# Cross attention written out: 33 steps in a row instead of two nested hardware loops, in a pre-norm decoder layer of 2048 tokens

## The chip, the core and the metric

The kernel runs on one core of one Trainium2 chip. The metric is the device time of one launch in microseconds, lower is better. Three runs of the kernel before gave a median of 3557.63 us (3551.98 to 3561.13).

## The reference

One decoder layer over 16 x 128 tokens of width 1024, all in float32:

```python
x = x + _L0_attn_ref(_layernorm(x, axis=-1), L0_attn_weight_qkv, L0_attn_weight_proj)
x = x + _L0_xattn_ref(_layernorm(x, axis=-1), ctx_4096, ctx_4096, ...)
x = x + _L0_ffn_ref(_layernorm(x, axis=-1), ...)
```

The change is in the second line. Cross attention projects the normed tokens to q and the context to k and v, mixes groups of four columns with the small `interference` matrices, and then attends with 16 heads in 4 channels each (64 pairs of head and channel, 16 columns wide), within one batch of 128 tokens:

```python
scores = jnp.einsum('bhqdm,bhkdm->bhqkm', qh, kh) / math.sqrt(dk)
weights = jax.nn.softmax(scores, axis=3)
out = jnp.einsum('bhqkm,bhkdm->bhqdm', weights, vh)
out = jnp.transpose(out, (0, 2, 1, 3, 4)).reshape(b, s, dm)
return out @ Wo.T + bo
```

## The kernel before

The kernel has four phases in a row: constants, self attention, cross attention (from about 2035 to 3213 us of the span), and the feed-forward part. Each phase writes a program for each of five queues: SP issues nearly all DMAs, TensorE (PE) multiplies, ScalarE (ACT), VectorE (DVE) and GpSimd (POOL) do the elementwise work. The order of the work is written out by hand for each engine; only semaphores tie them together, and each wait is for a count.

Cross attention takes the 2048 tokens in 4 blocks (`BLOCKS`) of 512 (4 tiles of 128), and each block in 8 groups g of 128 columns (8 slots, in 4 pairs). One step does two things at once: the projections (k, q, v) of group n, three units of 24 matmul passes, and the attention and output projection of the group before, m = n - 1. So there are 33 steps for 32 groups: step 0 has no attention, step 32 no projection. A step is described by a `Step` object, in which `n = b * 8 + g`. `norm=True` (g = 7) brings in the next block's load and moments, `cross=True` (g = 0 of the next block) stores the finished block and turns the normed tokens of the next.

A step of TensorE begins with `scores(0)`, the matmuls of line 1092. They wait for the stacks of keys and queries (`ca_kstack`, `ca_qstack`). The stacks go through DRAM: ScalarE makes `ca_qh` (line 1229) and VectorE `ca_ql` (line 1327) from the projection of q; SP stores them to `q_parts` (lines 962, 964), waits for the store (line 967) and loads them in another layout (line 929); the same for the keys at lines 951, 953 and 926. At the end of a step with `cross`, SP stores four tiles of the sum (line 981), waits for each store and loads the next block's (line 985), and only then goes on to its next step (line 949 and on).

Before the change the 33 steps are driven by `pipeline`, the same function that drives self attention: an outer hardware loop over the first three blocks (line 279), in it an inner loop of three rounds of two steps (line 273), then step 7 and the next block's step 0; the last block is written after the outer loop, with an inner loop of its own. In a loop the count `b` or `i` stands in a register of each engine, and each count of a wait that contains it is worked out by register instructions; such a wait may be an instruction of its own. TensorE's share of a step is some 212 weight loads and 212 matmuls.

Of the kernel before, what the change touches and what calls it, by code (L numbers as in the profile page):

```python
# [20 lines left out]
BLOCKS = TOKENS // BT  # L21
# [24 lines left out]
def f32(ap):  # L46
    return ap.bitcast(F32)
# [221 lines left out]
def pipeline(eng, first_block, step):  # L269


    def inner(b, steady):
        with eng.Fori(0, 3) as i:
            step(Step(b, i * 2 + 1, 1, steady=steady))
            step(Step(b, i * 2 + 2, 0, steady=steady))

    first_block()
    step(Step(0, 0, 0, attn=False, steady=False))
    with eng.Fori(0, BLOCKS - 1) as b:
        inner(b, True)  # L280
        step(Step(b, 7, 1, next_g=0, norm=True))
        step(Step(b + 1, 0, 0, cross=True))
    b = BLOCKS - 1
    inner(b, False)
    step(Step(b, 7, 1, nxt=False, steady=False))
    step(Step(b, 8, 0, proj=False, nxt=False, steady=False))

def self_attention_phase(nc, sems, ident, causal_t, mix, eps, x_rows, wqkv, wproj, w_nat, w_folded_hi, w_folded_lo, x1):
# [7 lines left out]
    with ExitStack() as ctx:  # L299
# [79 lines left out]
        def _(sp):  # L379
# [17 lines left out]
            def step(s):  # L397
# [21 lines left out]
                if s.cross:  # L419
                    for t in range(TILES):  # L420
                        sp.wait_ge(x1_stored[t], s.b * 16)
                        sp.dma_start(acc[:, t], tile_of(x_rows, s.b * TILES + t)).then_inc(acc_loaded[t], 16)

            pipeline(sp, first_block, step)
            for t in range(TILES):
                sp.wait_ge(x1_stored[t], 16 * BLOCKS)

        @block.gpsimd
        def _(pool):
            pool.sem_inc(w_split, 3)  # L430
            pool.sem_inc(p_split, QPG)
            nc.gpsimd.memset(diag[:], 0.0).then_inc(diag_zeroed, 1)

            def weights(n, u):

                pool.wait_ge(w_hi, n * U + (u + 1))
                nc.gpsimd.tensor_tensor(wl[:, u % 3], wraw[:, u % 3], f32(wh[:, u % 3]), ALU.subtract  # L437
                                        ).then_inc(w_split, 1)

            def first_block():  # L440
                for u in range(3):
                    weights(0, u)

            def step(s):
                if s.attn:
                    for h in range(QPG):
                        pool.wait_ge(p_hi, s.m * QPG + (h + 1))
                        nc.gpsimd.tensor_tensor(pl[:, h], praw[:, h], f32(ph[:, h]), ALU.subtract  # L448
                                                ).then_inc(p_split, 1)
                if s.proj:  # L450
                    for u in range(3, U):
                        weights(s.n, u)
                if s.nxt:
                    for u in range(3):
                        weights(s.n + 1, u)

            pipeline(pool, first_block, step)

        @block.tensor
        def _(pe):  # L460
# [13 lines left out]
            def step(s):  # L474
# [100 lines left out]
                if s.norm:  # L575
                    turn_groups(s.b + 1, range(4, 8))

            pipeline(pe, first_block, step)

        @block.scalar  # L580
# [200 lines left out]
def cross_attention_phase(nc, sems, ident, bias_qkv, eps, x1, ctxT, w_folded_hi, w_folded_lo, wo, k_parts, q_parts,  # L781
# [23 lines left out]
    with ExitStack() as ctx:  # L805
# [95 lines left out]
        def _(sp):  # L901
# [82 lines left out]
                        sp.wait_ge(x2_stored[t], s.b * 16)  # L984
                        sp.dma_start(acc[:, t], tile_of(x1_by_i, s.b * TILES + t)).then_inc(acc_loaded[t], 16)

            pipeline(sp, first_block, step)
            for t in range(TILES):
                sp.wait_ge(x2_stored[t], 16 * BLOCKS)

        @block.gpsimd
        def _(pool):
            pool.sem_inc(c_split, CRAW)
            pool.sem_inc(ow_split, 1)
            nc.gpsimd.memset(f32(kstack[:]), 0.0).then_inc(kstack_zeroed, 1)
            nc.gpsimd.memset(v[:], 0.0).then_inc(v_set, 1)

            def out_weights(s):
                if not s.attn:
                    return  # L1000
                pool.wait_ge(ow_hi, s.m + 1)
                nc.gpsimd.tensor_tensor(owl[:], owraw[:], f32(owh[:]), ALU.subtract).then_inc(ow_split, 1)

            def context_low(b):
                for k in range(KC):
                    pool.wait_ge(c_hi, b * KC + (k + 1))
                    nc.gpsimd.tensor_tensor(cl[:, k], craw[:, k % CRAW], f32(ch[:, k]), ALU.subtract  # L1007
                                            ).then_inc(c_split, 1)

            def normal_probs(s, t):  # L1010
                if not s.attn:
                    return
                for half in range(2):
                    pool.wait_ge(inv_done, (s.m * TILES + t) * 2 + (half + 1))
                    js = slice(half * SH, (half + 1) * SH)
                    nc.gpsimd.tensor_tensor(probs[:, t % 2, js], probs[:, t % 2, js],  # L1016
                                            inv[:, t % 2, js].unsqueeze(2).broadcast_to([P, SH, P]), ALU.mult
                                            ).then_inc(probs_ready, 1)

            def first_block():  # L1020
                context_low(0)

            def step(s):
                normal_probs(s, 0)
                out_weights(s)
                for t in range(1, TILES):
                    normal_probs(s, t)
                if s.norm:
                    context_low(s.b + 1)

            pipeline(pool, first_block, step)

        @block.tensor
        def _(pe):
# [156 lines left out]
                project(3, 0)  # L1191
                project(3, 1)

            pipeline(pe, first_block, step)

        @block.scalar
        def _(act):
# [105 lines left out]
                high_o(3)  # L1303
                next_context(3, 4, 5, 6, 7)

            pipeline(act, first_block, step)

        @block.vector
        def _(dve):
# [4 lines left out]
            def first_block():  # L1314
                ln.moments(dve, 0)
                ln.normalise(dve, 0)
# [119 lines left out]
                add_projected(3, 0)  # L1436
                add_projected(3, 1)

            pipeline(dve, first_block, step)

# [338 lines left out]
```

## Time and profile before

| | before |
|---|---|
| median of three runs | 3557.63 us (3551.98 to 3561.13) |
| the profiled execution, whole | 3559.21 us |
| its span, first to last instruction | 3557.5 us |
| TensorE busy, share of the span | 3379.9 us, 95% |
| VectorE, ScalarE, GpSimd busy | 1512.2, 1213.7, 1167.6 us |
| mean granted clock of TensorE | 0.975 |
| instructions in the trace | 50266 |
| instruction packets on DMA queues q8 and q14 | 86 and 26 |

The profile is of one execution. Busy times count work on an engine; register, branch and semaphore instructions are not counted as busy, though they can be looked up by their line. A view of stretches gives for each window of time its length, the busy time of PE, PEld (weight loads), DVE, ACT and POOL with their instructions, the granted clock (1.00 is 2.4 GHz, 0.50 is 1.2 GHz), the mean share of the DMA engines and GB/s. In a view in order of time a row ends with the idle time ahead of it and what ended it; "issue" means that the profile shows nothing that the engine waited for. Of branch instructions the names end in q (PEldq: TensorE's sequencer).

### The profile page before, as it was taken

To read this page: it belongs to the slowest core of one execution; us is meant where nothing else is said; L and a number is where in the kernel's file an instruction comes from. 1 tells how busy PE (TensorE), PEld (TensorE's weight loads), DVE (VectorE), ACT (ScalarE), POOL (GpSimd) and SP (SyncE) were. 2 spreads that over 40 slices of the span, in tenths; PEclk is the share of its full clock that TensorE was granted. 3 is DMA by queue.
4 is the path that set the end of the run, shared out by engine and by line. 5 is a ranking of instruction groups with operands and counts; after the bars stand their busy time and mean duration, and the time that the engine had idled before them with its cause. 6 is when DMAs were issued, how large, how long until landed. Compare 5 with 4: busy or idle time off the path is not lost. (4 is left out here: it accounts for less than half of the span.)

```text
span 3557.5 us, 50266 instructions
## 1 busy us (share of the span) xinstructions
PE 3379.9 (95%) x17716; PEld 2639.5 (74%) x17716; DVE 1512.2 (43%) x2413; ACT 1213.7 (34%) x2478; POOL 1167.6 (33%) x655
## 2 busy tenths in 40 slices
PE   6999999999999999999999789979979989998999
PEld 5788887888887788877778567767757767773587
DVE  3232342323333232432323246656666675662453
ACT  3223242322332232232322145555555554550100
POOL 4334343343434334343434222333333332330000
PEclk9999999999999999999999889989989999988999
DMA  4323344233424323342322167766776767744142
GB/s 170 121 94 118 106 142 149 100 113 106 148 97 154 121 94 119 130 160 77 98 74 88 57 218 194 217 198 198 213 221 173 201 202 239 193 132 160 36 136 77
DMA packets 165144, 501.94 MB, mean 141 GB/s; under 512 B 20384, under 2 KB 20384, under 8 KB 165032
## 3 DMA queue, kind: packets, MB, share of 16 engines
q1 hardware_dynamic: 155816, 466.76, 41.7%
q10 hardware_dynamic: 9216, 33.56, 2.6%
q8 instruction: 86, 1.41, 0.2%
q14 instruction: 26, 0.21, 0.0%
HBM read 416.35 MB, written 83.89 MB: 141 GB/s over the span
## 5 line engine op out<-in xcount | busy, mean ns | idle before, releaser
L437 POOL TENSOR_TENSOR sa_wl<-sa_wraw,sa_wh 128x1024 fp32r<-128x1024 f32 x192 | 458.1, 2399 | 776.6 <-ACT sa_wh L588 776.6
L53 PE MATMUL sa_u<-sa_ln_xh,sa_wh 128*128 128x512 f32 x1536 | 628.3, 409 | 4.4 <-DVE sa_ln_xl L246 4.4
L54 PE MATMUL sa_u<-sa_ln_xl,sa_wh 128*128 128x512 f32 x1536 | 599.9, 391 | 0.0
L55 PE MATMUL sa_u<-sa_ln_xh,sa_wl 128*128 128x512 f32 x1536 | 599.5, 390 | 0.0
L1016 POOL TENSOR_TENSOR ca_probs<-ca_probs,ca_inv 128x512 f32<-128x512 f32 x256 | 263.7, 1040 | 750.8 <-DVE ca_inv L1368 750.8
L448 POOL TENSOR_TENSOR sa_pl<-sa_praw,sa_ph 128x1024 fp32r<-128x1024 f32 x128 | 317.8, 2513 | 443.5 <-ACT sa_ph L641 443.5
L53 PE MATMUL sa_pr<-sa_ph,sa_oh 128*128 128x512 f32 x1024 | 428.4, 418 | 0.1
L739 DVE TENSOR_TENSOR sa_acc<-sa_pr,sa_acc 128x512 f32<-128x512 f32 x256 | 176.3, 690 | 539.6 <-PE sa_pr L55 539.6
L54 PE MATMUL sa_pr<-sa_pl,sa_oh 128*128 128x512 f32 x1024 | 400.7, 391 | 0.0
L55 PE MATMUL sa_pr<-sa_ph,sa_ol 128*128 128x512 f32 x1024 | 400.0, 391 | 0.0
L53 PEld LDWEIGHTS sa_u<-sa_ln_xh,sa_wh 128*128 128x128 f32 x1536 | 289.4, 188 | 83.4 <-issue 24.1
L54 PEld LDWEIGHTS sa_u<-sa_ln_xl,sa_wh 128*128 128x128 f32 x1536 | 289.3, 188 | 72.2 <-issue 14.9
L55 PEld LDWEIGHTS sa_u<-sa_ln_xh,sa_wl 128*128 128x128 f32 x1536 | 289.3, 188 | 61.2
L606 ACT ACTIVATE sa_qT<-sa_u 128x512 f32<-128x512 f32 x128 | 76.4, 597 | 723.4 <-PE sa_u L55 723.4
L1249 ACT ACTIVATE ca_probs<-ca_s,ca_negtop 128x128 f32<-128x128 f32 x1024 | 286.6, 385 | 4.1
L731 DVE TENSOR_TENSOR sa_ol<-sa_o,sa_oh 128x512 fp32r<-128x512 f32 x128 | 88.3, 690 | 422.4 <-ACT sa_oh L653 422.4
L53 PE MATMUL ca_u<-ca_ch,ca_wh 128*128 128x512 f32 x512 | 224.1, 438 | 13.6 <-POOL ca_cl L1007 13.6
L53 PEld LDWEIGHTS sa_pr<-sa_ph,sa_oh 128*128 128x128 f32 x1024 | 192.5, 188 | 56.2 <-issue 15.3
L54 PEld LDWEIGHTS sa_pr<-sa_pl,sa_oh 128*128 128x128 f32 x1024 | 192.5, 188 | 53.5 <-issue 15.3
L55 PEld LDWEIGHTS sa_pr<-sa_ph,sa_ol 128*128 128x128 f32 x1024 | 192.3, 188 | 43.8
L1359 DVE TENSOR_REDUCE ca_total<-ca_probs 128x4 f32<-128x512 f32 x256 | 174.2, 681 | 86.9 <-ACT ca_probs L1249 82.0
L588 ACT ACTIVATE sa_wh<-sa_wraw 128x1024 fp32r<-128x1024 f32 x192 | 201.8, 1051 | 16.6 <-DMA sa_wraw<-in_wqkv 16.6
(174 smaller groups left out, 5338.7 us busy)
## 6 DMA issues: line engine op xcount, KB each, us to landing
sa_wraw<-in_wqkv SPq DMA_DIRECT2D x192, 512.0 KB, 3.6
sa_praw<-in_wproj SPq DMA_DIRECT2D x128, 512.0 KB, 3.5
ca_wh<-w_folded_hi SPq DMA_DIRECT2D x96, 512.0 KB, 5.7
ca_wl<-w_folded_lo SPq DMA_DIRECT2D x96, 512.0 KB, 6.5
ca_kstack<-k_parts SPq DMA_DIRECT2D x192, 128.0 KB, 4.4
ca_qstack<-q_parts SPq DMA_DIRECT2D x96, 256.0 KB, 4.0
ca_owraw<-in_wo SPq DMA_DIRECT2D x32, 512.0 KB, 4.0
sa_nat<-in_w_nat SPq DMA_DIRECT2D x24, 512.0 KB, 4.7
```

Source lines behind the costliest of these rows:

```text
L53: nc.tensor.matmul(out, ah, bh, start=(first and i == 0), stop=False)
L54: nc.tensor.matmul(out, ah, bl, start=False, stop=False)
L55: ins = nc.tensor.matmul(out, al, bh, start=False, stop=(last and i == len(parts) - 1))
L437: nc.gpsimd.tensor_tensor(wl[:, u % 3], wraw[:, u % 3], f32(wh[:, u % 3]), ALU.subtract).then_inc(w_split, 1)
L448: nc.gpsimd.tensor_tensor(pl[:, h], praw[:, h], f32(ph[:, h]), ALU.subtract).then_inc(p_split, 1)
L588: nc.scalar.activation(wh[:, u % 3], wraw[:, u % 3], ACT.Copy).then_inc(w_hi, 1)
L606: nc.scalar.activation(dst[u], u_ps[u % 2][:], ACT.Copy).then_inc(u_copied, 1)
L731: nc.vector.tensor_tensor(ol[:, t % 2], o_ps[t % 2][:], f32(oh[:, t % 2]), ALU.subtract).then_inc(o_split, 1)
L739: nc.vector.tensor_tensor(part, pr_ps[half][:], part, ALU.add).then_inc(pr_free, 1)
L1016: nc.gpsimd.tensor_tensor(probs[:, t % 2, js], probs[:, t % 2, js], inv[:, t % 2, js].unsqueeze(2).broadcast_to([P, SH, P]), ALU.mult).the ...
L1249: ins = nc.scalar.activation(probs[:, t % 2, j], s_ps[:, j * P:(j + 1) * P], ACT.Exp, scale=CROSS_SCALE, bias=negtop[:, j:j + 1])
L1359: nc.vector.tensor_reduce(total[:, t % 2, js], probs[:, t % 2, js], AX.X, ALU.add).then_inc(total_done, 1)
```

## The change

Cross attention's five engine programs call a new function `unrolled` in place of `pipeline`. It makes the same 33 steps in the same order with the same operations, waits and DMAs, but as straight code: no hardware loop is left in this phase, and `b` and `g` are numbers, so each count of a wait and each DRAM address is a constant. Self attention and the feed-forward part keep their loops.

```diff
+def unrolled(first_block, step):
...
+    first_block()
+    step(Step(0, 0, 0, attn=False, steady=False))
+    for b in range(BLOCKS):
+        last = b == BLOCKS - 1
+        for g in range(1, 7):
+            step(Step(b, g, g % 2, steady=not last))
+        if not last:
+            step(Step(b, 7, 1, next_g=0, norm=True))
+            step(Step(b + 1, 0, 0, cross=True))
+    step(Step(BLOCKS - 1, 7, 1, nxt=False, steady=False))
+    step(Step(BLOCKS - 1, 8, 0, proj=False, nxt=False, steady=False))
...
-            pipeline(sp, first_block, step)
+            unrolled(first_block, step)
...
-            pipeline(pool, first_block, step)
+            unrolled(first_block, step)
...
-            pipeline(pe, first_block, step)
+            unrolled(first_block, step)
...
-            pipeline(act, first_block, step)
+            unrolled(first_block, step)
...
-            pipeline(dve, first_block, step)
+            unrolled(first_block, step)
```

## Rows read from the trace of the kernel before

**Rows 1.** The page, part 1: engine, busy us (share of span) xinstructions.
```profile
PE 3379.9 (95%) x17716; PEld 2639.5 (74%) x17716; DVE 1512.2 (43%) x2413; ACT 1213.7 (34%) x2478; POOL 1167.6 (33%) x655
```

**Rows 2.** Stretch of cross attention: us, busy us (xinstructions), clock, DMA, GB/s.
```profile
2035.00:3213.00 1178.00, 1064.86 (x6912) 829.90 (x6912) 719.30 (x1268) 598.22 (x1620) 389.43 (x322) 0.95 0.68 200
```

**Rows 3.** TensorE's waits, steps 1 to 31: total us, times, longest us.
```profile
PE ca_s L1092 <- DMA ca_qstack<-q_parts: 24.8, 23, 4.3
PE ca_s L1092 <- issue: 21.0, 2, 10.6
PE ca_x L53 <- DVE ca_ol L1374: 13.1, 6, 3.4
```

**Rows 4.** TensorE in order of time, heads of steps 9, 10, 17, 25, 26.
```profile
2378.44 1.22 PE L1092 MATMUL ca_s<-ca_kstack,ca_qstack 96*128 96x256 f32 x4 [10.41 <-issue]
...
2413.20 0.73 PE L1092 MATMUL ca_s<-ca_kstack,ca_qstack 96*128 96x256 f32 x4 [0.68 <-DMA ca_qstack<-q_parts]
...
2665.39 1.21 PE L1092 MATMUL ca_s<-ca_kstack,ca_qstack 96*128 96x256 f32 x4 [10.59 <-issue]
...
2946.01 0.74 PE L1092 MATMUL ca_s<-ca_kstack,ca_qstack 96*128 96x256 f32 x4 [1.29 <-DMA ca_qstack<-q_parts]
...
2981.91 1.22 PE L1092 MATMUL ca_s<-ca_kstack,ca_qstack 96*128 96x256 f32 x4 [4.33 <-DMA ca_qstack<-q_parts]
```

**Rows 5.** TensorE's branches, outer (L279) and inner loop (L273): ns min/median/max, first, last.
```profile
L279 PEldq COMPARE_BRANCH  x6: 74/5060/6708, 563.8 to 2942.6; - x6
...
L273 PEldq COMPARE_BRANCH  x24: 76/215/247, 189.6 to 3142.4; - x24
```

**Rows 6.** DMA queues in 2446:2573 (all), 3144:3176 and 2360:2384: packets, MB, share.
```profile
q1 hardware_dynamic: 9942, 25.00, 69.8%
...
q8 instruction: 2, 0.03, 0.5%
q14 instruction: 2, 0.02, 0.1%
...
q8 instruction: 4, 0.07, 1.0%
```

**Rows 7.** TensorE in order of time: start of steps 8 and 28.
```profile
2326.30 0.63 PE L1092 MATMUL ca_s<-ca_kstack,ca_qstack 96*128 96x256 f32 x2
...
3049.08 0.50 PE L1092 MATMUL ca_s<-ca_kstack,ca_qstack 96*128 96x256 f32 x2 [0.39 <-DMA ca_qstack<-q_parts]
```

**Rows 8.** Stretches of steps 8-11, 16-19, 24-27, 9, 25.
```profile
2326.30:2478.00 151.70, 134.07 (x882) 105.02 (x880) 87.64 (x153) 77.77 (x208) 47.26 (x40) 0.95 0.65 189
2612.60:2768.20 155.60, 135.76 (x882) 106.24 (x880) 87.68 (x153) 78.15 (x209) 47.29 (x40) 0.93 0.64 186
2902.80:3049.10 146.30, 134.56 (x882) 105.39 (x880) 87.84 (x153) 75.45 (x207) 47.32 (x40) 0.97 0.67 197
2378.40:2413.20 34.80, 34.08 (x212) 26.64 (x213) 20.48 (x36) 16.32 (x48) 10.59 (x9) 0.92 0.66 190
2946.00:2981.90 35.90, 31.58 (x212) 24.68 (x212) 20.51 (x36) 16.81 (x48) 10.59 (x9) 0.99 0.90 288
```

**Rows 9.** Waits of SP's queue, 2941 to 2982 us.
```profile
SPq L985 <- DMA x<-ca_acc: 7.9, 4, 5.2
```

**Rows 10.** Stretches of steps 11-14, 19-22, 27-30, 31.
```profile
2446.20:2573.90 127.70, 126.33 (x849) 98.77 (x849) 81.56 (x144) 67.72 (x193) 42.33 (x36) 1.00 0.70 197
2736.30:2863.90 127.60, 126.21 (x849) 98.74 (x849) 81.23 (x143) 67.59 (x192) 42.33 (x36) 1.00 0.71 197
3017.10:3144.50 127.40, 126.33 (x849) 98.81 (x849) 81.31 (x144) 66.70 (x193) 42.38 (x36) 1.00 0.70 198
3144.50:3175.80 31.30, 31.30 (x213) 24.82 (x214) 20.22 (x36) 16.73 (x47) 10.59 (x9) 1.00 0.59 157
```

**Rows 11.** ScalarE's table loads at line 1217; waits from 2400 to 2573 us.
```profile
L1217 ACT ACT_TABLE_LOAD  x9: 1283/1283/1283, 2079.9 to 2797.3; - x9
...
ACT ca_owh L1237 <- PE ca_o_ps L55: 10.2, 5, 2.7
```

## The prediction

> **What bounds the kernel now.** I read the page first: TensorE (PE) is busy 95% of the span [rows 1]. Then the stretch of cross attention alone: 1178 us with TensorE busy 1064.9 us, so its idle time there is 113 us, and its granted clock is 0.95 in the mean, not 1.00 [rows 2]. The other engines have room: VectorE (DVE) 719 us and ScalarE (ACT) 598 us of 1178. So only what TensorE waits for can change the time. Its list of waits between the first and the last full step [rows 3] is to be read as three kinds: 24.8 us in 23 waits for the query stack that comes by DMA at the head of a step; 21.0 us in two waits of 10.4 and 10.6 us for nothing that the profile shows ("issue"); and 13.1 us inside steps 7, 15 and 23, for VectorE. I call the steps by their place in the row of 33: 0 to 32. Step 8, 16 and 24 are those with cross=True; the outer loop branches back after 8 and 16 and runs on into the last block after 24.
>
> **The two waits.** They stand exactly where the outer loop branches back: before the scores of step 9 (10.41 us) and of step 17 (10.59 us). Before step 25, where the same loop ends and nothing is taken, the same place costs 1.29 us, and it is a DMA wait [rows 4]. The branch itself shows it too: TensorE's outer COMPARE_BRANCH goes up to 6708 ns, its inner one has a median of 215 ns [rows 5]. While TensorE stands, four instruction packets arrive on its queue q8 (2360 to 2384 us) [rows 6]. I read this as a loop body that has to be fetched anew after the long jump.
> A rule of the Trainium skill would price the edit otherwise: "Advanced Engine Details and Errata", section Control Flow Timing, gives about 108 ns for a compare-and-branch. An estimate from that page is 15 branches by 0.108 us, 1.6 us, most of it ahead of the array: no measurable change. The row of 6708 ns differs, and the measurement decides.
>
> **Part 1, the two taken outer branches: removed.** First reading: the wait minus what is late next. Next is the DMA of the query stack, 1.29 us at the untaken edge: 10.41 - 1.29 and 10.59 - 1.29, so 18.4 us. But TensorE's stop was also time in which others caught up, so I take the longer reading. The kernel holds the comparison itself: steps 8 to 11 of each block do the same work, and their stretches, from the first score matmul of step 8 to that of step 12 and of their like [rows 7], last 151.7, 155.6 and, without the branch, 146.3 us [rows 8]. The difference is 5.4 and 9.3 us, together 14.7 us. Why less than 18.4: after the untaken edge SP's queue is late. It stores four tiles, waits for them (7.9 us), loads four, and only then stores the keys of the next step [rows 9]; the query stack of step 26 lands 4.33 us late [rows 4], where with the branch step 10 waits 0.68 us [rows 4]. Against it runs the clock: after a taken branch step 9 has 0.92 granted, step 25 has 0.99 [rows 8]. Both are inside the 14.7 us. Bounds: twice the poorer, 10.7 us; twice the better, 18.6 us.
>
> **Part 2, the inner loops: eight taken branches and four exits removed.** The taken branch takes TensorE 215 ns [rows 5], but its sequencer is ahead of the array there, and the waits at these heads are put down to the DMA [rows 3]. Own term: 0. If the cover went, 8 x 0.2 = 1.6 us.
>
> **Part 3, counts as constants instead of registers.** Register work goes from all five queues. Its value on the path can be read by three like stretches of four steps: with the block's count in a register 127.7 and 127.6 us, with it as a constant (last block) 127.4 us, all at clock 1.00 [rows 10]. That is 0.25 us per four steps for one of two counts. Both counts over the twelve such steps of the first three blocks: 3 x 0.25 x 2 = 1.5 us; for the last block 0.25. The bound from the other side is step 31, which is all constants already: 31.3 us against 127.4/4 = 31.85 [rows 10]; 0.55 x 24 steps in loops = 13 us, but this step loads no next weights, so its DMAs are fewer (157 GB/s against 198), and I put little on it. Nothing in it can cost time by itself. I take 1.3 us, with 0 and 13 as ends.
>
> **Part 4, ScalarE's table loads.** Nine of 1283 ns stand at loop heads [rows 11], for a state that the head cannot know; written out, most should go. Cover: ScalarE waits right behind them for TensorE's last projection, 10.2 us in 5 waits up to 2.7 us [rows 11]. Own term: 0; without cover it would be at most 9 x 1.28 = 11.5 us of gain.
>
> **Part 5, code that must now be fetched.** In the four replayed steps from 2446 to 2573 us no instruction packet arrives at all, in step 31, which is straight code, two on q8 and two on q14 [rows 6]. Replayed are four steps in each of four blocks, so 16 x 2 = 32 more packets on q8 and as many on q14. Cost: step 31 fetches and is the shortest of all (31.3 us) [rows 10], so 0. From the other side: at the outer edge four packets go with 10.5 us of standstill [rows 4, 6], 2.6 us each if wholly exposed, 32 x 2.6 = 83 us. Nearest is step 31, since it is the same kind of code in the same kind of step; I take 0.
>
> **Sum.** 14.7 + 1.3 = 16.0 us off. The profiled execution took 3559.2 us, 1.7 of them around its span of 3557.5; it would take 3543.2. The median of the three runs before is 3557.6, 1.6 lower, which gives 3541.6; I say 3542 us, 0.45% faster. About 0.3%, 10.7 us, is what a measurement of this kernel can tell from no change, so the line between faster and same lies at 3546.9.
>
> **Rivals.**
> *Given back (chance 0.17).* SP's queue becomes the bound at all three edges alike, each edge gives only what the poorer one gave or less, and the stores, the four loads and the stacks together make the stacks of steps 9, 10, 17 and 18 land later still. For: the 4.33 us of step 26 [rows 4]. Against: it is all in the 146.3 us. Price: 2 x 5.4 less 2 x 2, some 7 us off: 3551 us, no change that can be told.
> *The fetch comes to the path (0.09, slower).* Straight code is fetched by every engine while the DMA engines are 70% busy [rows 10]. The place is TensorE's block boundary, with 32 more packets. From 16.0/32 = 0.5 us exposed per packet on, the gain is gone; at 1.0 us it is 32 - 16 = 16 us slower, 3574 us. Against it speaks every straight step: 31, and 25 and 26, whose waits belong to the DMA of the stack. For it: other engines' queues have hardly run such long straight code here.
> *More than the comparison shows (0.12).* The heads of the steps get rid of part of their 24.8 us [rows 3], since SP, with no register work between its issues, has the query stack there earlier, as in step 31, whose every microsecond is busy [rows 10]. With the 18.4 us of the first reading and half of the 13 us: 25 us off, 3533 us.
> TensorE's inner branches, of two steps with 213 matmuls and as many weight loads each [rows 10], are a rival too: they might stall as the outer ones do and stand hidden under the DMA's name. If all 24.8 us were theirs, the time would be 3517 us. The median of 215 ns speaks against it; chance 0.01. The rule that bears on it is in the Trainium skill, "Runtime: NRT & Kernel Launch", section Instruction fetch mechanics: a taken branch whose target is outside the current two-page window has to fetch before it goes on. By that rule this kernel's inner branches should stand as long as the outer; the trace does not agree there (215 ns) and agrees for the outer ones (6.7 us).
>
> **How the numbers follow.** The forecast has 0.61: from 10.7 to 20 us off, 3538 to 3547. It is the likeliest, so 3542 is said. The range for 8 in 10 takes in the forecast, most of the given-back case and half of the third: 3532 to 3552. Faster by over 0.3%: 0.59 of the forecast, 0.12 and 0.01, so 0.72. Within 0.3%: 0.02 and 0.17, and a fetch that eats just the gain, 0.02: 0.21. Slower: the rest of the fetch case, 0.07.
>
> **What would show it.** Right: no wait for "issue" before the scores of steps 9 and 17, but one of 0.5 to 2.5 us for the query stack; about 4 us for it at 10, 18 and 26; the stretch from step 8 to 12 near 146 us in all three blocks; some 30 more packets on q8; four-step stretches at 127 us; fewer table loads at the step's head. Wrong: waits for "issue" at places that move from step to step (fetch), steps 10 and 18 waiting over 6 us (given back), or a lower clock in the plain steps.

## The result, and the profile after

Twelve runs of each kernel: 3550.26 us (3542.18 to 3565.29) after, 3560.57 us (3550.41 to 3563.31) before. The ratio is 0.9977, with a 95% interval of 0.9967 to 0.9988: faster by 0.23%, some 8 us. That is half of the 0.45% forecast. It lies inside the range, but on the "within 0.3%" side of the line, which was given 0.21 against 0.72 for faster. Here and below a distance in us is worked out from the ratio, times 3560 us; the medians alone differ from it by up to 4 us (10 us here).

The profiled execution has a span of 3549.4 us against 3557.5. Its queues of instruction packets, as the page has them (packets, MB, share):

```profile
q8 instruction: 108, 1.77, 0.2%
q14 instruction: 47, 0.39, 0.0%
```

They were 86 and 26: 22 packets more for TensorE's program, 21 more for the others'. TensorE's waits from step 1 to step 31, as in [rows 3] (total us, times, longest):

```profile
PE ca_s L1110 <- issue: 46.9, 26, 7.1
PE ca_x L53 <- DVE ca_ol L1392: 12.9, 6, 3.4
```

Two things are to be seen. The label has moved: the profile now puts all 26 down to "issue", though at each of them the last piece of the query stack lands 0.09 us ahead of the matmul, so they are waits for the stack. (The label goes with TensorE's own code: e3 below, where TensorE alone is straight, has it, and e1 and e4, where TensorE keeps its inner loop, have not.) At steps 9 and 17 before, the stack had landed 10.0 and 9.3 us ahead: those two were no waits for it. And the sum has hardly moved: 24.8 + 21.0 = 45.8 us before [rows 3], 46.9 us now. (Step 1's wait, for the first stack of the phase, is 4.3 us of the first sum and 7.1 us of the second.) Where has it gone? First the edges (TensorE in order of time, heads of steps 9, 10, 17, 25 and 26, as [rows 4]):

```profile
2362.65 0.35 PE L1110 MATMUL ca_s<-ca_kstack,ca_qstack 96*128 96x256 f32 x1 [0.83 <-issue]
...
2399.44 0.55 PE L1110 MATMUL ca_s<-ca_kstack,ca_qstack 96*128 96x256 f32 x1 [5.32 <-issue]
...
2650.47 0.36 PE L1110 MATMUL ca_s<-ca_kstack,ca_qstack 96*128 96x256 f32 x1 [0.58 <-issue]
...
2938.74 0.36 PE L1110 MATMUL ca_s<-ca_kstack,ca_qstack 96*128 96x256 f32 x1 [2.33 <-issue]
...
2973.97 0.36 PE L1110 MATMUL ca_s<-ca_kstack,ca_qstack 96*128 96x256 f32 x1 [2.19 <-issue]
```

10.41 and 10.59 us are 0.83 and 0.58 us now. Then the stretches, in the order of [rows 8] and [rows 10]: steps 8-11, 16-19, 24-27, and the plain steps 11-14, 19-22, 27-30.

```profile
2319.40:2466.60 147.20, 134.17 (x881) 105.21 (x880) 87.66 (x153) 75.50 (x205) 46.65 (x40) 0.96 0.68 197
2607.10:2752.90 145.80, 133.41 (x881) 104.59 (x879) 87.67 (x153) 75.86 (x206) 47.18 (x40) 0.97 0.68 201
2892.30:3039.60 147.30, 134.38 (x882) 105.42 (x880) 87.68 (x153) 76.68 (x207) 47.34 (x40) 0.97 0.69 200
2433.20:2568.20 135.00, 130.22 (x848) 102.19 (x848) 81.31 (x145) 67.17 (x193) 42.40 (x36) 0.96 0.67 187
2720.10:2854.40 134.30, 127.43 (x848) 99.93 (x848) 81.91 (x145) 68.07 (x193) 42.39 (x36) 0.99 0.67 191
3006.90:3137.10 130.20, 125.91 (x849) 98.75 (x849) 81.63 (x144) 67.37 (x192) 42.39 (x36) 1.00 0.69 197
```

The stretches around the edges came out at 147.2 and 145.8 us, where 146 was forecast. The plain stretches, where nothing but a count was to change, went from 127.7, 127.6 and 127.4 us to 135.0, 134.3 and 130.2: that is the half that is missing. (The windows share one step, so they are not to be added up. Without overlap, from the starts of steps: steps 8-11 and their like 13.2 us less, the four steps after them 5.8, 4.8 and 2.1 us more, steps 1-7 2.6 us less, 3.1 us less in all. Another 4.3 us less stands ahead of step 1, 3.6 of it in self attention, which the change does not touch. Its last matmul ends between 2028.7 and 2036.5 us in the traces of all the kernels here that share its code, so 3.6 us lies within what chance makes of it, and a difference of a few microseconds between two traces says little.)

One plain step shows the way. SP's queue in step 13, before and after (start us, us from first to last, x count):

```profile
2530.51 0.33 SPq L962 DMA_DIRECT2D q_parts<-ca_qh  x1
2531.31 0.33 SPq L964 DMA_DIRECT2D q_parts<-ca_ql  x1
2536.12 1.27 SPq L929 DMA_DIRECT2D ca_qstack<-q_parts  x3
```

```profile
2519.95 0.33 SPq L980 DMA_DIRECT2D q_parts<-ca_qh  x1
2520.75 0.33 SPq L982 DMA_DIRECT2D q_parts<-ca_ql  x1
2527.63 1.27 SPq L947 DMA_DIRECT2D ca_qstack<-q_parts  x3
```

Counted from the step's first matmul the store of q's high part stands at the same place (20.39 and 20.36 us), the weight loads ahead of it to 0.2 us; then its landing takes 7.6 us, not 5.5, the load goes out 2 us later, and TensorE waits 2.44 us at the head of step 14, where it waited 0.36 us. The DMA view of that stretch has one instruction packet on q8, that of before has none:

```profile
q8 instruction: 1, 0.02, 0.4%
...
q_parts<-ca_qh SPq DMA_DIRECT2D x1, 256.0 KB, 7.6
```

The landings show what happens here. A store reports its landing in 16 shares. In step 13 before, those of q's high part come within 0.3 us (2535.77 to 2536.06 us). After, 15 of them have come by 2526.03 us and the last at 2527.57; of the low part 15 by 2526.62 and the last at 2527.97. An instruction packet of 16 KB is under way from 2525.42 to 2526.46 us. As it ends, what is left of the stores goes out in a row, one 2 KB packet after the other, till 2527.5 us. The DMA view of 2526.2 to 2527.5 us (a slice of its line of rates is 0.03 us) has nothing else:

```profile
GB/s 0 0 0 0 0 0 0 0 63 0 0 0 0 0 63 0 0 0 0 0 0 63 0 0 0 0 0 63 0 63 0 0 63 0 63 0 0 63 0 0
...
q1 hardware_dynamic: 10, 0.02, 5.4%
```

So one share of each store was held up behind the instruction packet, while the others were long through. Step 21, ahead of the longest plain wait (2.91 us), shows much the same, with two shares late.

Over all 32 steps of the trace after, the store of q's high part takes 6.57 us in the mean in 13 cases in which an instruction packet of 8 or 16 KB starts from 1 us before its issue to its landing, and 5.91 us in the 19 others; its low part 6.68 against 5.67 us (14 and 18), the loads of the stack 6.28 against 5.58 us (16 and 16). Before, the first of these is 6.54 us (10) against 5.68 us (22). And again it is one share that lags: where a 16 KB packet starts in that time (9 and 11 of the 32 stores of the high and the low part), the last share lands 0.68 and 1.08 us behind the fourteenth in the mean, elsewhere 0.20 and 0.20 us; the fourteenth itself takes 5.85 and 5.76 us with a packet, 5.84 and 5.52 us without. Over the whole trace these are correlations; the experiments had to show that they make the loss.

### The profile page after: what moved, and what is told of

The parts are those of the page before. It is cut to its first block and busy times, and to the rows that moved or that the text cites. A ratio compares the mean times of both kernels' runs of the same rounds, so it can differ in the third digit from the quotient of the medians.

```text
span 3549.4 us, 47509 instructions
## 1 busy us (share of the span) xinstructions
PE 3372.0 (95%) x17716; PEld 2635.6 (74%) x17716; DVE 1508.8 (43%) x2413; ACT 1203.7 (34%) x2470; POOL 1167.7 (33%) x655
## 5 line engine op out<-in xcount | busy, mean ns | idle before, releaser
L53 PE MATMUL ca_u<-ca_ch,ca_wh 128*128 128x512 f32 x512 | 225.0, 439 | 13.6 <-POOL ca_cl L1025 13.6
L606 ACT ACTIVATE sa_wh<-sa_wraw 128x1024 fp32r<-128x1024 f32 x192 | 201.9, 1052 | 16.1 <-DMA sa_wraw<-in_wqkv 16.1
```

Source lines behind the costliest of these rows:

```text
L53: nc.tensor.matmul(out, ah, bh, start=(first and i == 0), stop=False)
L606: nc.scalar.activation(wh[:, u % 3], wraw[:, u % 3], ACT.Copy).then_inc(w_hi, 1)
```

## The experiments

All are timed against the kernel before. Kernels e1 to e4 write out one of the two loops, or do so on some engines only, with a function `walk(eng, first_block, step, outer_loop, inner_loop)` that makes the same steps with a hardware loop where its flag says so.

**e1: only the outer loop written out.** Each block keeps its inner loop.

```diff
-            unrolled(first_block, step)
+            walk(sp, first_block, step, False, True)   # likewise on the other four
```

> Cross attention with only the outer loop written out: four blocks in a row, each with its inner hardware loop of three rounds on every engine. Theory 'fetch packets': what the change gained at the two outer edges (some 18 us) was partly given back because instruction packets of straight code stand among the DMAs of the query stack and lengthen its round trip; here the inner loops are replayed without fetches, so the edges' gain stays whole: 14 to 18 us off the kernel before, ratio 0.995 to 0.996, waits for the query stack of 0.2 to 0.8 us at steps 11 to 14 and 19 to 22, some 90 packets on q8. Rival 'edges give back': SP's queue is late after each edge and that alone eats the gain; then this kernel is as slow as the straight one, ratio 0.9977. Rival 'constants': SP issuing earlier without register work reorders its DMAs; one of two counts is constant here, so about half of the loss stays, ratio 0.9966.

Measured: 3546.02 us, ratio 0.9950 (0.9936 to 0.9964), 18 us off. TensorE's waits, in steps 2 to 30:

```profile
PE ca_s L1141 <- DMA ca_qstack<-q_parts: 25.3, 19, 4.2
```

The edges are gone (1.7 and 1.9 us at steps 9 and 17), and the plain steps' waits are those of before: over the 20 heads that stand neither at an edge nor just behind one (steps 3 to 7, 11 to 15, 19 to 23, 27 to 31) TensorE waits 10.0 us here, 11.7 us before and 23.6 us in the straight kernel. So an edge gives back nothing beyond what was counted, and with half the counts as constants no half of the loss is there. q8 has 81 packets.

**e2: only the inner loop written out.**

```diff
+            walk(sp, first_block, step, True, False)   # likewise on the other four
```

> The outer loop kept, its inner loop written out (its body is then eight steps). Theory 'fetch packets': both outer branches still cost 10 us each and the fetches of straight code are added, so 4 to 10 us slower than before, ratio 1.001 to 1.003, about 108 packets or more on q8. Rival 'edges give back': the edges are as before, so the time is as before, ratio 1.000. Rival 'constants': half of the counts are constants, 2 to 5 us slower, ratio 1.001.

Measured: 3573.46 us, ratio 1.0033 (1.0021 to 1.0045), 12 us slower. The first row holds both edges (10.7 and 10.2 us) and waits of the last block, the second step 1's 6.2 us:

```profile
PE ca_s L1141 <- issue: 30.6, 8, 10.7
PE ca_s L1141 <- DMA ca_qstack<-q_parts: 25.0, 19, 6.2
```

q8 has 114 packets and q14 58. Straight code alone, without the edges' gain, is a loss. "Edges give back" has it at 1.000 and falls; the 12 us are a little over the 4 to 10 expected.

**e3: TensorE straight, the other four with inner loops.**

```diff
+            walk(pe, first_block, step, False, False)   # the other four: False, True
```

> TensorE's program straight as in the change; the other four engines have the outer loop written out and keep the inner one. Theory 'fetch packets': TensorE has the most packets and the largest (16 KB), so most of the loss is here: 8 to 11 us off the kernel before, ratio 0.997 to 0.9977. Rival 'constants' (SP's register work): SP is as in e1, so the same time as e1. Rival 'edges give back': the same time as e1 and as the straight kernel.

Measured: 3554.96 us, ratio 0.9981 (0.9972 to 0.9991): 11 us behind e1, as slow as the straight kernel. SP's program is that of e1. (The list below counts step 1's 6.9 us, which e1's leaves out; over steps 2 to 31 the waits at these heads are 41.4 us here and 26.7 us in e1.)

```profile
PE ca_s L1141 <- issue: 48.3, 27, 6.9
```

**e4: the counterpart, TensorE with its inner loop, the others straight.**

```diff
+            walk(pe, first_block, step, False, True)   # the other four: False, False
```

> The counterpart: TensorE keeps its inner loop (outer written out), the other four engines are straight. Theory 'fetch packets': only packets of 8 KB are added, some 20, so a smaller loss: 12 to 16 us off, ratio 0.9955 to 0.9966. Rival 'constants': SP's register work is gone here, so the whole loss is here: ratio 0.9977.

Measured: 3547.66 us, ratio 0.9958 (0.9945 to 0.9971): 3 us behind e1, less than the intervals tell apart. The rival "constants" had it at 0.9977, with all of SP's counts constant, and falls. Together e1, e3 and e4 put most of the loss on TensorE's code: 27 packets more on q8 (81 to 108) against 10 on q14 (37 to 47). They do not clear the other four engines wholly. The profiled execution of e4 is the slowest of its five (3555.70 us), and TensorE's list of waits in it has (step 1's 6.3 us counted):

```profile
PE ca_s L1141 <- DMA ca_qstack<-q_parts: 39.2, 24, 6.3
```

Over the 20 plain heads that is 16.1 us, between e1's 10.0 and e3's 25.1.

**e6, e7, e8: packets without code.** To e1 ScalarE adds two transfers a step; e7 has 128 columns in place of 4096, e8 issues them before `exps(1, 0)`.

```diff
+                    act.wait_ge(extra_done, m * 32 + 32)
+                    for i in range(2):
+                        act.dma_start(extra_dst[i:i + 1], extra_src).then_inc(extra_done, 16)   # 1 x 4096 each
```

> e1 (outer loop written out, inner loops kept) plus two transfers of 16 KB from DRAM to DRAM in each step with attention, issued by ScalarE right behind the high part of q, so that they run beside the stores of q's parts. They stand for instruction packets of the same size; no instruction fetch is added beyond their own few. Theory 'fetch packets' as delay of the query stack: the head waits grow by 0.5 to 1 us a step, 10 to 30 us slower than e1, ratio to the kernel before 0.998 to 1.003. Rival 'the fetch itself' (TensorE or another engine stands at a block boundary): as e1, ratio 0.995.

> The control of e6: the same two transfers at the same place, of 512 bytes each. Theory 'fetch packets': it is the packet's time on a DMA engine that delays, so as e1, ratio 0.995 to 0.996. If it is as slow as e6, the issues on ScalarE's queue or the mere count of transfers cost the time and e6 says nothing of packets.

> As e6, but the two 16 KB transfers are issued before the exponentials of the second tile, about half a step ahead of the stores of q and near those of k. Theory 'fetch packets': the keys' stack has some 8 us of slack at the head of a step, so little is lost: 0 to 5 us slower than e1, ratio 0.995 to 0.997. Rival 'any added traffic costs': as e6.

Measured: e6 0.9964 (0.9949 to 0.9978), e7 0.9951 (0.9934 to 0.9968), e8 0.9983 (0.9968 to 0.9997). The trial does not say what it was made for. A transfer of 16 KB written by hand becomes 16 packets of 1 KB, of some 46 ns each, while an instruction packet is one of 16 KB that takes about 1 us. (e6 issued them 1.5 us ahead of the store of q, in the median, and they went out 4.2 to 4.6 us behind its issue, so they did run beside it.) Its waits for the stack are those of e1 (25.8 us in 22), its ratio is not told apart from e1's or e7's. e8 is slow, a miss of my expectation, and by what shows in its waits by another way: the two issues stand ahead of the exponentials on ScalarE's queue, and TensorE waits for these in nearly every step, where e1 has 1.0 us in 3:

```profile
PE ca_s L1144 <- ACT ca_probs L1302: 10.3, 27, 0.4
```

**e9, e10, e12: give the query stack slack.** If the loss comes by way of the stack's round trip, it must go when the stack is early, whatever the code looks like. SP issues the next k weights (1 MB) behind q's stores and loads:

```diff
                     stack_keys(s.par, 1, k_parts[1])
-                    next_weights(s, 0)
...
                     stack_queries(2, q_parts[1])
+                    next_weights(s, 0)
                     next_weights(s, 1)
```

e9 is the straight kernel with this order, e10 e1 with it, e12 both loops with it.

> The straight kernel with one change in SP's order: the two 512 KB loads of the next k weights are issued behind the stores and loads of q's parts, not ahead of them. q's stores then need not stand behind 1 MB in the DMA queues (the store of k's low part, with nothing ahead of it, lands in 2.1 us, q's in about 6). So the query stack gets some 3 us of slack at the head of each plain step. Theory 'fetch packets delay the query stack': with slack the delays vanish, so this kernel is as fast as e10, within 4 us, both at ratio 0.990 to 0.993. Rival 'the fetch itself stops an engine': it stays 8 to 10 us behind e10. Rival 'weights late': the k weights become the wait at the head of a step and nothing is gained over the straight kernel, ratio 0.998.

> e1 (outer loop written out, inner loops kept) with SP's new order. Theory 'fetch packets': few delays were left in e1, so the slack is worth only its remaining head waits, some 5 to 15 us more than e1: ratio 0.991 to 0.994. Rival 'weights late': as e1 or slower.

> Both loops kept as before, SP's new order alone: what the order is worth without any change of loops. The two outer edges still stand 10 us each; head waits of plain steps go: 5 to 12 us off, ratio 0.997 to 0.9985. With e9 and e10 it says what loops cost once the query stack has slack: the theory has e9 and e10 18 to 22 us faster than this one.

Measured: e9 3530.15 us, 0.9913 (0.9898 to 0.9929); e10 3526.45 us, 0.9904 (0.9887 to 0.9921); e12 3542.52 us, 0.9953 (0.9938 to 0.9969). q's high part now lands in 3.3 us (median of all steps), where e1 has 6.0. Two of these go beyond what was expected: e12 was to gain 5 to 12 us and gained 17, and e10 was to come to 0.991 at best. The straight kernel's distance to its looped twin e1 was 0.0027, some 10 us; between e9 and e10 it is 0.0009, 3 us. The times alone leave that open, as their intervals, of 0.0015 to 0.0017 to either side, take in both 0 and 10 us; the traces decide it. e9 has 108 packets on q8 like the straight kernel; its waits at the same matmuls are nearly gone, and what shows instead is the weights, at 15 of some 30 steps:

```profile
PE ca_u L53 <- DMA ca_wl<-w_folded_lo: 18.7, 15, 2.1
...
PE ca_s L1141 <- issue: 5.3, 3, 2.3
```

For each of the 20 plain heads, take the round trip of the stack (from the issue of the store of q's high part to the last landing of the stack), note whether a packet on q8 starts from 1 us before it to its end, and add up what TensorE waits at the head:

| | packets on q8 | plain heads with one | round trip with one, us | without | TensorE waits at the 20, us |
|---|---|---|---|---|---|
| before | 86 | 3 | 12.9 | 11.4 | 11.7 |
| straight | 108 | 15 | 12.4 | 11.6 | 23.6 |
| e1 | 81 | 3 | 12.3 | 11.4 | 10.0 |
| e3 | 108 | 14 | 12.6 | 11.7 | 25.1 |
| e9 | 108 | 8 | 9.4 | 8.8 | 0.0 |
| e10 | 81 | 2 | 8.9 | 8.7 | 0.0 |

The packets still lengthen the round trip in e9, but it has 3 us to spare, and TensorE waits at none of the 20. In the last column 13.6 us lie between the straight kernel and e1, the size of the loss (10 us by the times), and nothing between e9 and e10.

In e12, with loops, the weights cost 8.4 us in 8, in e10 13.4 in 11. The edges are worth 17 us between e12 and e10 (0.0049) and 14 us between e12 and e9; I had expected 18 to 22.

**e5 and e11: both phases.** The outer loop of self attention written out too, inner loops kept; e11 adds SP's new order.

```diff
-            pipeline(pe, first_block, step)
+            walk(pe, first_block, step, False, True)   # self attention, all five engines
```

> e1 with the outer loop of self attention written out too, inner loops kept in both. In self attention the two taken outer branches stand before waits of 3.9 and 2.9 us of TensorE, so by the same theory 5 to 7 us more come off: ratio to the kernel before 0.993 to 0.994. Rival: self attention's edges hide other waits that come up in their place, ratio 0.995 as e1.

> e5 (outer loops of both attention phases written out, inner ones kept) with SP's new order in cross attention: the fastest version that the theory points to. 30 to 38 us off, ratio 0.9895 to 0.992, if the two gains add up.

Measured: e5 3534.39 us, 0.9928 (0.9911 to 0.9945), 26 us off; e11 3518.91 us, 0.9886 (0.9871 to 0.9901), 41 us off and the fastest here. At self attention's edges the waits of 1.83 and 2.06 us and of 1.13 and 1.80 us are gone from TensorE's timeline. Its stretch in e5:

```profile
29.00:2025.00 1996.00, 1976.28 (x9600) 1586.33 (x9600) 644.62 (x883) 572.49 (x793) 767.49 (x318) 1.00 0.32 114
```

That stretch, from the first turn to the end of self attention's matmuls, is 1996 us in e5 and 2003 us before, with as many matmuls (9600). Self attention's last matmul ends at 2020.9 us in e5 and 2021.1 in e11, 8 us below the lowest of the other traces. Straight code was not needed for it: q8 has 75 packets. Both came out just beyond the fast end of what was expected.

## Where the prediction was right and where it failed

*The outer branches (part 1): right in mechanism and size.* The waits named went to 0.83 and 0.58 us, below the 1.29 forecast; the stretches behind them came to within 1.3 us of 146. 14.7 us was the term, 13.2 us the same count in the profile, and 18 us in e1's time (14 by the medians).

*The inner branches (part 2), the constants (part 3), the table loads (part 4):* e1 and e4 differ by 3 us, less than the intervals tell apart, and the wrong way, so there is no sign that register counts or the other engines' inner branches were worth anything; taking TensorE's inner branches out (e3) made it slower. The 1.3 us of part 3 can't be told from 0. (Its own working gives 1.5 + 0.25, not 1.3, which changes nothing.) The nine table loads at the step's head (L1217, [rows 11]) are gone, as forecast; at the exponentials there are four, where there were three, and no time can be put to it. The stalled-inner-branch rival falls: in e1, with every inner branch kept, the waits at the heads of steps 2 to 31 are 26.7 us, and with none they are 40.0.

*Code that must be fetched (part 5): here the prediction failed.* It put the cost of the added packets at 0, because step 31, straight already, was the shortest. What the runs show is some 10 us: e3 against e1 (11 us), and the straight kernel against e1 (10 us). The step it was read from could not show the cost. Step 31 loads no next weights, a reason for which part 3 had put little on that same step, and TensorE waits neither at its head nor at that of step 32, for which the stack lands 1.1 us early. The rival priced the cost, but named TensorE's block boundary as the place. It came through the DMA engines instead: the query stack lands just in time at every plain step (0.68 us at step 10 [rows 4], 0.2 to 0.8 us at most others), so a round trip that takes 0.8 to 1.5 us longer (before, straight, e1 and e3) is paid in full. Over the 20 plain heads the waits went from 11.7 to 23.6 us. The number of packets was off too: 32 more on each of two queues were forecast, 22 and 21 came; on q8 that is 27 more for the straight code and 5 fewer for the edges (86 to 81 in e1). The slower rival had the direction and "from 0.5 us a packet the gain is gone"; 10 us over 27 packets is 0.4 us each, just short of it. Against this, e9 shows that the same 108 packets cost nothing at these heads once the stack has slack.

*What was luck:* the range holds the time, and the price of "given back", 3551 us, is all but the measured one, but that is not what happened. The sum of a gain at the edges that was forecast and a loss that was put at 0 happens to stand there.

*Given back at the edges:* the 5.32 and 4.77 us at steps 10 and 18 were forecast as "about 4", and step 26 too, which has 2.19. In e1 the first two are 2.64 and 3.35 us, where 0.68 and 2.09 stood before, so of the rise a little under half is the edge's. The term of 14.7 us held that already, and it is not where the gain went.

*The clock:* step 8-11 stretches have 0.96 and 0.97 where 0.95 and 0.93 were granted [rows 8]; the plain stretch 11-14 fell from 1.00 to 0.96. The granted clock goes to its lower level right behind the waits of 2.00 and 2.44 us at the heads of steps 12 and 14 (2466.6 and 2533.5 us) and comes back:

```profile
2468.10:2471.50 3.40, 3.40 (x12) 2.71 (x11) 0.62 (x2) 2.38 (x9) 0.00 (x0) 0.50 0.65 258
2471.50:2533.00 61.50, 59.56 (x407) 46.53 (x405) 39.38 (x71) 31.31 (x87) 21.20 (x18) 1.00 0.67 176
2533.00:2539.80 6.80, 6.30 (x19) 5.26 (x20) 1.54 (x2) 2.38 (x9) 0.00 (x0) 0.50 0.68 273
```

Those are 10.2 us at half the clock. Of the 7.3 us that the stretch grew by, TensorE's idle time is 3.4 us (1.4 to 4.8) and its busy time, with as many matmuls, 3.9 us (126.33 [rows 10] to 130.22): such a wait is paid twice, once for itself and once for the clock behind it. In the second plain stretch it is 5.5 us idle and 1.2 us busy, in the third, all at 1.00, 3.2 us idle and nothing busy.

Not settled: how much of the loss the other four engines' code brings, since e4's time puts it at 3 us, inside the intervals, while its trace has longer waits than e1's. No transfer written by hand had the form of an instruction packet. That it is mainly TensorE's straight code, and that it costs by way of the query stack, is shown by e1, e3 and e9; that a packet delays one share of a transfer and not the others is read from the landings.

## What to carry to other kernels

Write out the loop whose body is too long to be replayed, and keep the inner one that is replayed without fetches: here that gives twice the gain of straight code. Before pricing added code at nothing, look for a DMA round trip that lands just in time, since instruction packets share the DMA engines with it; one straight step without such a wait proves nothing for the others. And ask what stands in the queue ahead of the critical transfer: moving 1 MB of weights behind it was worth 17 us, as much as the outer loop (18 us).

## What the runs showed of the hardware

TensorE replays a loop body of two steps, some 424 matmuls and as many weight loads, without a single instruction packet ([rows 6], 127 us), while the outer body, four steps as written, costs it 10.4 and 10.6 us of standstill at its branch, 3.9 and 2.9 us in self attention. With eight steps in the body (e2) the edge costs the same, 10.7 and 10.2 us: it looks like a restart, not a reload in proportion to the length. The Trainium skill, "Runtime: NRT & Kernel Launch", section Instruction fetch mechanics, says that crossing a block boundary in straight code is mostly hidden; this case's traces agree for the engine itself, which in e9, with as many packets as the straight kernel, waits 0.0 us at the 20 plain heads; they do not for the DMAs beside it, as e3 shows with 11 us.

An instruction packet of 16 KB held up one of the 16 shares in which a 256 KB store lands: in step 13 the packet took 1.04 us, fifteen shares had landed by 2526.03 us, and the last came at 2527.57, with the load that waits for the store behind it.

A 16 KB transfer from DRAM to DRAM as one row went out as 16 packets of 1 KB (e6): a size given in the program is not a packet size.
